# A two-layer decoder on one core: attention scores over a head's own 32 rows in the cross and late groups

## What was changed

In cross and late groups a score product contracts over the 32 rows of its own head alone, straight from `Kf`; the zero-padded copies of the keys are made for alibi groups only, in one place for all stages, and `Kf` has four buffers instead of two. A new function `both` issues the product of one maximum unit and the two products of one score unit one behind the other, and then their masks; for late groups the order of the maximum units' heads is changed, so that the three heads are different ones. Products and masks of a unit are separated in all three stages, so in alibi too the masks come behind all products of `both`. The cross mask of a maximum unit becomes one product of 308 columns. In late groups the sums of a stage are cut in two parts, with `both` between them. In alibi groups the third maximum unit of a quarter moves behind the sums.

```diff
     if kind == "late":
-        return [(g, [(t, 1, S, 0)]) for t in range(T) for g in range(GH)]
+        return [(g, [(t, 1, S, 0)]) for t in range(T) for g in (2, 3, 0, 1)]
...
-        Qr, Kf, Qf = sb("Qr", [P, NG, S], F16), sb("Kf", [P, 2, S], F16), sb("Qf", [P, NG, S], F16)
+        Qr, Kf, Qf = sb("Qr", [P, NG, S], F16), sb("Kf", [P, NG, S], F16), sb("Qf", [P, NG, S], F16)
...
+        def head(g):
+            return slice(32 * g, 32 * (g + 1))
...
                 for u in range(EXP_UNITS[ph]):
-                    if u == 2 and select:
-                        keys_alone(n + 2)
...
-            keys_alone(LATE)
-            pool.wait_ge(sm["down_ready"], B * EXPERTS)
-            keys_alone(LATE + 1)
             root("late", B - 1)
...
+            def max_products(n, u):
+                ph, b, i = group_of(n)
+                if u == 0:
+                    if ph == "alibi":
+                        pe.wait_ge(sm["alone_done"], n + 1)
+                    else:
+                        pe.wait_ge(sm["kf_done"], n + 1)
...
+                g, parts = max_units(ph)[u]
+                bank = take_bank(("max", n, u))
+                for e, (t0, tiles, w, c) in enumerate(parts):
+                    for t in range(t0, t0 + tiles):
+                        rows, keys = (slice(0, P), alone[:, n % NG, g]) if ph == "alibi" else (head(g), Kf[head(g), n % NG])
+                        last = nc.tensor.matmul(bank[:, c + (t - t0) * w:c + (t - t0 + 1) * w],
+                                                Qr[rows, i, t * P:(t + 1) * P], keys[:, 0:w],
+                                                start=(e == 0 and t == t0), stop=(ph == "late"), skip_group_check=True)
...
+            def max_masks(n, u):
...
+                elif ph == "cross":
+                    nc.tensor.matmul(bank[:, 0:T * C], ident16, pen[:, b].rearrange("p t c -> p (t c)"),
+                                     start=False, stop=True, skip_group_check=True).then_inc(sm["a_ready"], 1)
...
+            def score_products(n, u):
...
+                for e, (k, q0, c) in enumerate(key_stages(ph)[u // 2]):
+                    for h in range(2):
+                        g = 2 * (u % 2) + h
+                        rows, keys = (slice(0, P), alone[:, n % NG, g]) if ph == "alibi" else (head(g), Kf[head(g), n % NG])
+                        last = nc.tensor.matmul(pair_bank[0:m, use % 2, h, c:c + S - q0], keys[:, k * P:k * P + m],
+                                                Qf[rows, i, q0:S], start=(e == 0), stop=(ph == "late"),
+                                                skip_group_check=True)
...
+            def both(m, mj, me, n, j, e):
...
+                for u, _ in us:
+                    max_products(m, u)
+                for v, _ in es:
+                    score_products(n, v)
+                for u, _ in us:
+                    max_masks(m, u)
+                for v, _ in es:
+                    score_masks(n, v)
...
             def step(n):
...
+                    both(m, mj, 0, n, j, 0)
+                    if group_of(n)[0] == "late":
+                        if m < end:
+                            maxima(m, mj, first=1, last=2)
+                        if j == 0 and n + 2 < end:
+                            select_k(n + 2)
+                        for s in done:
+                            sum_values(of, s, last=1)
+                        if j == 3 and n + 1 < end:
+                            turn_maxima(n + 1, min(n + 3, end))
+                        both(m, mj, 2, n, j, 1)
+                        for s in done:
+                            sum_values(of, s, first=1)
+                        if m < end:
+                            maxima(m, mj, first=3)
+                    else:
+                        both(m, mj, 1, n, j, 1)
+                        if j == 0 and n + 2 < end:
+                            select_k(n + 2)
+                        if j == 3 and n + 1 < end:
+                            turn_maxima(n + 1, min(n + 3, end))
+                        for s in done:
+                            sum_values(of, s)
+                        if m < end:
+                            maxima(m, mj, first=2)
```

More of the change, by code:

```diff
@@ L316, in decoder @@
         sums = sb("sums", [P, S])
-        Qr, Kf, Qf = sb("Qr", [P, NG, S], F16), sb("Kf", [P, 2, S], F16), sb("Qf", [P, NG, S], F16)
+        Qr, Kf, Qf = sb("Qr", [P, NG, S], F16), sb("Kf", [P, NG, S], F16), sb("Qf", [P, NG, S], F16)
         Mneg = sb("Mneg", [P, 2, T, P], F16)
         probs = sb("probs", [P, 10, 2 * S])
[L322 to L329, removed]
+        alone = probs[:, 6:10].bitcast(F16).rearrange("p a b -> p (a b)").rearrange("p (i g s) -> p i g s", i=NG, g=GH)
+        def head(g):
+            return slice(32 * g, 32 * (g + 1))
         diag = sb("diag", [P, 8, 2, P])
@@ L502, in keys_alone @@
             def keys_alone(n):
-                kw = C if group_of(n)[0] == "cross" else S
                 pool.wait_ge(sm["kf_done"], n + 1)
                 nc.gpsimd.tensor_tensor(
-                    alone_of(n)[:, :, 0:kw], Kf[:, n % 2, 0:kw].unsqueeze(1).to_broadcast([P, GH, kw]),
-                    c16[:, K_HEAD:K_HEAD + GH].unsqueeze(2).to_broadcast([P, GH, kw]), ALU.mult)\
+                    alone[:, n % NG], Kf[:, n % NG].unsqueeze(1).to_broadcast([P, GH, S]),
+                    c16[:, K_HEAD:K_HEAD + GH].unsqueeze(2).to_broadcast([P, GH, S]), ALU.mult)\
                     .then_inc(sm["alone_done"], 1)
@@ L524, in step @@
                     root(*norm)
-                select = n + 2 < chain_end(n)
                 if ph != "late":
-                    if select:
+                    if n + 2 < GROUPS:
                         keys_alone(n + 2)
@@ L679, in take_k @@
                 act.wait_ge(sm["ksel_ready"], n + 1)
-                nc.scalar.activation(Kf[:, n % 2, 0:kw], sel_bank[:, 0:kw], ACT.Identity,
+                nc.scalar.activation(Kf[:, n % NG, 0:kw], sel_bank[:, 0:kw], ACT.Identity,
                                      bias=qconst[:, NG:NG + 1]).then_inc(sm["kf_done"], 1)
@@ L1057, in take_k @@
                 dve.wait_ge(sm["ksel_ready"], n + 1)
-                nc.vector.tensor_tensor(Kf[:, n % 2], sel_bank[:], keypos[:], ALU.add).then_inc(sm["kf_done"], 1)
+                nc.vector.tensor_tensor(Kf[:, n % NG], sel_bank[:], keypos[:], ALU.add).then_inc(sm["kf_done"], 1)
             def maxima(n, j, first=0, last=None):
@@ L1489, in select_k @@
                 products(sel_bank[:, 0:kw], pairs, sm["ksel_ready"])
-            def maxima(n, j, first=0, last=None):
+            def max_products(n, u):
                 ph, b, i = group_of(n)
-                if j == 0 and first == 0:
-                    pe.wait_ge(sm["alone_done"], n + 1)
+                if u == 0:
[3 more added lines that the diff above has]
+                        pe.wait_ge(sm["kf_done"], n + 1)
@@ new lines, in max_products @@
+                if ph == "late":
+                    last.then_inc(sm["a_ready"], 1)
+            def max_masks(n, u):
+                ph, b, i = group_of(n)
+                bank = ring_bank[:, RING["max", n, u] % 2]
+                if ph == "alibi":
+                    for t, _, w, c in max_units(ph)[u][1]:
+                        last = nc.tensor.matmul(bank[:, c + t * P:c + w], ident16, c16[:, K_MASK:K_MASK + w - t * P],
+                                                start=False, stop=True, skip_group_check=True)
+                    last.then_inc(sm["a_ready"], 1)
+                elif ph == "cross":
+                    nc.tensor.matmul(bank[:, 0:T * C], ident16, pen[:, b].rearrange("p t c -> p (t c)"),
+                                     start=False, stop=True, skip_group_check=True).then_inc(sm["a_ready"], 1)
@@ L1513, in turn_maxima, with maxima @@
+            def maxima(n, j, first=0, last=None):
+                for u, _ in chunk(max_units(group_of(n)[0]), MAX_CHUNK[group_of(n)[0]], j)[first:last]:
+                    max_products(n, u)
+                    max_masks(n, u)
             def turn_maxima(n, others):
@@ L1520, in turn_maxima @@
                 last.then_inc(sm["mt_ready"], 1)
-            def scores(n, j, first=0, last=None):
[L1523 to L1545, removed]
@@ new lines, in score_products @@
+            def score_products(n, u):
+                ph, b, i = group_of(n)
+                if u == 0:
+                    pe.wait_ge(sm["qfin_done"], n + 1)
+                use = units_before(n) + u
+                pe.wait_ge(sm["s_free"], use + 1)
+                m = C if ph == "cross" else P
+                for e, (k, q0, c) in enumerate(key_stages(ph)[u // 2]):
[5 more added lines that the diff above has]
+                                                skip_group_check=True)
+                if ph == "late":
+                    last.then_inc(sm["s_ready"], 1)
@@ new lines, in score_masks @@
+            def score_masks(n, u):
+                ph, b, i = group_of(n)
```

(53 more changed lines are left out.)

## The computation

```python
# "alibi": causal self-attention with a linear position bias
scores = einsum('bhqd,bhkd->bhqk', q, k) / sqrt(8) + bias          # 512 x 512 per head
probs  = softmax(where(causal, scores, -inf)); out = probs @ v
# "cross": 77 context tokens, masked per batch
scores = where(mask == 0, -inf, einsum(q, k) / sqrt(8)); out = softmax(scores) @ v   # 512 x 77 per head
# "late": softmax over all 512 keys first, causal mask after it
alpha = softmax(einsum(q, k) / sqrt(8)); alpha = where(causal, alpha, 0); out = alpha @ v
```

## Where the time went without the edit

| what | value |
|---|---|
| median of 3 runs | 989.88 us (987.9 to 990.19) |
| the profiled execution's own time | 986.61 us |
| its span | 984.5 us |
| busy, share of the span | PE 86%, PEld 44%, DVE 70%, ACT 56%, POOL 39% |
| granted TensorE clock, mean | 0.958 |
| chain that ended last | PE 59%, DVE 21%, ACT 8%, issue 5%, POOL 5% |

### Profiler output for the unedited kernel

One profiled execution on the slowest core, in us unless ns is written; L12 is line 12 of the kernel. 1 busy time (PEld: TensorE's weight loads), 2 busy tenths in 40 slices (PEclk: granted clock), 3 DMA queues, 4 the chain that ended last, 5 costly groups with the idle time before them and its releaser, 6 DMA issues.

```text
span 984.5 us, 17746 instructions
## 1 busy us (share of the span) xinstructions
PE 844.6 (86%) x7045; PEld 430.0 (44%) x7045; DVE 684.8 (70%) x1534; ACT 549.6 (56%) x797; POOL 386.9 (39%) x411
## 2 busy tenths in 40 slices
PE   2699999999889878999988799989989897999655
PEld 1245555555555445555655333333333332333324
DVE  4777777776565557888898777777777744446597
ACT  3255555565666554545553366656657476678444
POOL 2334344442244452200010556565756540522654
PEclk9999999999999999999998799999999899999857
DMA  9000000001000000000000000000000000000001
GB/s 279 31 1 2 1 1 2 1 1 50 1 2 2 1 1 1 1 1 2 1 1 1 1 2 1 1 1 2 1 1 1 1 1 1 0 0 1 0 1 44
DMA packets 3905, 10.97 MB, mean 11 GB/s; under 512 B 1110, under 2 KB 1622, under 8 KB 3491
## 3 DMA queue, kind: packets, MB, share of 16 engines
q1 hardware_dynamic: 3824, 9.83, 3.1%
HBM read 8.78 MB, written 1.05 MB: 10 GB/s over the span
## 4 chain that ended last, share of the span: by engine, by line
PE 59%; DVE 21%; ACT 8%; issue 5%; POOL 5%; DMA 1%; SPq 0%; POOLq 0%; DVEq 0%; ACTq 0%
PE sum_bank L1585 13%; PE ring_bank L1503 10%; PE pair_bank L1362 8%; DVE Mneg L1067 7%; PE pair_bank L1536 6%; PE sum_bank L1362 4%; PE sel_bank L1362 4%; PE ring_bank L1362 4%; ACT probs L697 2%; POOL ex L491 2%; DVE stats L930 2%; ACT O L649 1%; PE ring_bank L1594 1%; POOL probs L558 1%; PE pair_bank L1766 1%
## 5 line engine op out<-in xcount | busy, mean ns | idle before, releaser
L1067 DVE TENSOR_REDUCE Mneg<-ring_bank 128x1 f16<-128x512 f32 (+3 forms) x576 | 313.0, 577 | 97.3 <-PE ring_bank L1503 59.6
L697 ACT ACTIVATE probs<-pair_bank 128x1024 f32<-128x1024 f32 (+2 forms) x256 | 240.4, 969 | 119.0 <-PE pair_bank L1536 54.1
L506 POOL TENSOR_TENSOR probs<-Kf,c 128x2048 f16<-128x2048 f16 (+1 forms) x32 | 68.8, 2151 | 179.3 <-DVE Kf L1058 118.1
L550 POOL TENSOR_TENSOR diag<-probs,seen 128x256 f32<-128x256 f32 x128 | 92.7, 729 | 95.2 <-ACT probs L697 94.2
L1503 PE MATMUL ring_bank<-stage,Qr 128*128 128x512 f16 x256 | 97.7, 402 | 28.0 <-DVE Mneg L1067 20.5
L1503 PE MATMUL ring_bank<-probs,Qr 128*128 128x77 f16 (+4 forms) x512 | 99.2, 256 | 20.3 <-DVE Mneg L1067 13.3
L1585 PE MATMUL sum_bank<-probs,Vone 128*9 128x128 f32 (+4 forms) x1024 | 90.3, 436 | 1.5 <-ACT probs L697 1.0
L483 POOL TENSOR_TENSOR rstd<-rstd,half 128x4 f32<-128x4 f32 x24 | 24.3, 1012 | 148.8 <-DVE rstd L942 148.6
L755 ACT ACTIVATE probs<-pair_bank 128x512 f32<-128x512 f32 x72 | 42.6, 594 | 62.3 <-PE pair_bank L1362 62.3
L1536 PE MATMUL pair_bank<-Qf,stage 128*128 128x512 f16 x256 | 76.6, 384 | 0.5 <-ACT probs L697 0.5
L506 POOL TENSOR_TENSOR stage<-Kf,c 128x2048 f16<-128x2048 f16 x16 | 57.6, 3600 | 45.2 <-PE sum_bank L1362 31.3
(11 more groups left out here) (279 smaller groups left out, 1704.7 us busy)
## 6 DMA issues: line engine op xcount, KB each, us to landing
stage<-w_split_dram SPq DMA_DIRECT2D x1, 2304.0 KB, 15.3
w<-w_down_dram SPq DMA_DIRECT2D x1, 1152.0 KB, 5.0
x<-x_in_dram SPq DMA_DIRECT2D x4, 256.0 KB, 3.8
out_dram<-x SPq DMA_DIRECT2D x4, 256.0 KB, 2.1
c<-k_dram SPq DMA_DIRECT2D x1, 641.0 KB, 6.2
diag<-pen_in_dram SPq DMA_DIRECT2D x1, 616.0 KB
w<-penT_in_dram SPq DMA_DIRECT2D x1, 616.0 KB
we<-w_slots_dram SPq DMA_DIRECT2D x1, 576.0 KB, 16.2
```

What stands on the lines that cost most here:

```text
L506: nc.gpsimd.tensor_tensor(alone_of(n)[:, :, 0:kw], Kf[:, n % 2, 0:kw].unsqueeze(1).to_broadcast([P, GH, kw]), c16[:, K_HEAD:K_HEAD + GH].u ...
L550: nc.gpsimd.tensor_tensor(diag[:, u], probs[:, u].rearrange("p (r c) -> p r c", r=2)[:, :, k * P:(k + 1) * P], seen[:].unsqueeze(1).to_bro ...
L697: nc.scalar.activation(probs[:parts, (i * units + u) % slots].rearrange("p (a b) -> p a b", a=2)[:, :, 0:width], pair[:, :, 0:width], ACT. ...
L1067: last_part = nc.vector.tensor_reduce(Mneg[:, i % 2, t:t + tiles, 32 * g + M_ROW], bank[:, c:c + tiles * w].rearrange("p (t k) -> p t k", ...
```

## A guess before measuring

TensorE, busy 229 of 254 us in late, was taken to set that stage by its order and length. From 989.9 us, 19 for late and 2 for cross (21), alibi zero, gave about 969 us, 8 times in 10 between 942 and 992.

## Measured

Run time went up by 4.0%.

The change made the kernel slower: 1028.92 us (median of 4 runs, 1023.28 to 1029.65) against 988.89 us before (median of 4), ratio 1.0397 with a 95% interval of 1.0352 to 1.0442. The profiled execution took 1029.53 us, its span is 1027.7 us, and the mean granted clock of TensorE is 0.894 (0.958 before).

A forecast was written before the change was run, and what follows sets the result against it.

The forecast's parts named there:

- strongest rival: Late: trios do not overlap but shape changes are still paid, 0.4 over 64 quarters, about 1016 us; slower given 0.16.
- The forecast for cross: Cross: 130 us on 16 groups, 8.1 each; shorter products, masks staying and shape changes added, counted as 2 us gained.
- The 3.35 us for a quarter of a late group: Late: one quarter of a group was said to repeat every 3.35 us, from 675.64 to 678.99.
- A trio takes about 0.3 us: Late: a maximum product and two score products side by side take 0.3 us instead of 0.645, weight loads included.
- Late gains 19 us: Late: a net saving of 0.3 us per quarter over 64 quarters makes 19 us.
- 0.69 saved a quarter: Late: two trios per quarter at 0.3 us instead of 0.645 each save about 0.69 us.
- 0.4 for changes of shape: Late: two more gaps per quarter for changes of array shape, judged by an existing gap of 0.22, cost 0.4 us.
- Alibi: zero: Alibi, 180 us: products stay and the first maximum is handed over later, at a cost of zero.
- TensorE alone is full: Alibi: TensorE, not VectorE, is full, 167 against 133 us busy, so the later hand-over costs zero.

## Afterwards

### Why the prediction was wrong

The prediction was 969 us, faster by 21; the kernel took 1028.9, slower by 40. Cross alone lost 39 us where 2 of gain were forecast.

**The main cause is TensorE's granted clock in cross.** With 32-row products side by side it fell from 0.98 to 0.68 over the stage, in long stretches to 0.50, and cross went from 109.3 to 148.4 us. Two runs show it. With cross back on 128 rows and everything else of the change kept, its clock was 0.96 and the kernel took 994.1 us instead of 1028.9. And with six useless 128-row products added to every cross group, the 32-row ones kept, the clock was 1.00 and the kernel took 1008.0 us: 21 us faster by doing more. Of the 39 us, 5 are the new order (masks behind the products, a maximum unit's mask as one product of 308 columns): with 128 rows everywhere, the new order kept in cross and late, and a clock of 1.00, cross took 114.3 us against 109.3 before. The other 34 (148.4 less 114.3) go with the clock. Why the clock falls with 32 rows is not settled: with the products on one strip, one behind the other, it still fell, to 0.82 over the stage. Side by side saved cross next to nothing even at full clock: three groups took 22.2 us (7.48, 6.30 and 8.41), and the same three on 128 rows in the same order 22.4.

**The step that failed was to sum durations of rows at the clock of the kernel before.** The prediction took every product at the length it had at full clock, and had no term for the clock and no rival that lowers it, though it took the 128 rows from all score products of cross. Its strongest rival, products that do not overlap while the shapes must be paid, has the wrong mechanism: they overlap, in late and in cross, where a maximum product and both score products of a unit start within 0.02 us of each other (264.64 to 264.66 us). The forecast for cross was also read off the wrong stretch: the 130 us from 220 to 350 us begin with 27 us of alibi, and cross itself took 109.3 us, 6.8 a group and not 8.1. The 3.35 us for a quarter of a late group is one quarter's, and a group of 15.16 us makes 3.79 on the mean. The sum uses neither figure.

**"A trio takes about 0.3 us": right.** The three products of a trio (one for a maximum, two for scores) start at one time in late, and the next work follows 0.32 us later, the change of shape included. With the 128 rows and the key copies gone, a late group at full clock is 1.71 us shorter (15.80 against 14.09, both in the new order).

**"Late gains 19 us": near at full clock, in part by luck, and not in the stage.** A group without extra work went from 15.16 to 14.09 us, an estimated 17 us over 16 groups; it may be high, since two groups with a batch's extra work, at a clock of 1.00 in both kernels, gained only 0.48 each (17.63 to 17.15 and 15.86 to 15.38). The forecast was 0.69 saved a quarter less 0.4 for changes of shape, 0.3. Measured, a quarter saved 0.43 with the changes of shape in it, and the new order, which had no term, cost 0.16: two terms were off and nearly made up for each other. The stage gained 3.6 (254.4 to 250.8) while its clock fell to 0.91: in the 100 us from 720 us on with a clock of 1.00 the gain is there; at the start (0.91 up to 672 us), from 672 to 720 us (0.86) and at the end (0.68) it is given back. What is lost there, some 13 us by that estimate, is worked out as the difference and was not isolated by a run with the clock held in late.

**"Alibi: zero": wrong by 7 us (202 to 209).** No product was removed there, yet the masks moved behind the scores and the third maximum behind the sums, and VectorE's waits for maximum products rose from 14.1 to 38.9 us over the stage. VectorE then frees the banks later, and TensorE's weight loads waited 31.4 us for them. The step that failed was that TensorE alone is full, so that a later hand-over to VectorE is free. With alibi back in the old order and cross on 128 rows those waits were 16.0 and 9.0 us (14.1 and 9.0 before), and the 14 groups behind the first took 182.52 us, where they took 187.88 in the changed kernel and 182.54 before. So 5.3 of the 7 are the order; most of the rest lies in the first group, whose length differs from kernel to kernel (10.85 to 13.23 us) and not with the order.

**What is left.** With 32 rows in late groups alone and alibi in its old order the kernel takes 990.3 us, ratio 0.9989 (0.9950 to 1.0029): the parts that lose are undone, but what late gains is eaten by the clock (0.92 in late, and one more fall in cross, 118.8 us against 114.3) and by the new order, which costs cross 5 us and late 0.64 a group.

### What to carry to other kernels

Before a change that gives TensorE less of the array to fill, look at stretches where it already waits, and put a term into the sum for half the clock over the stretches that follow; compare the granted clock by stage before the durations. Packing products paid here in late, whose clock stayed at 0.92 (11 us over the whole kernel with the order held, the key copies gone included); in cross it saved next to nothing even at full clock, 22.2 against 22.4 us for three groups. And change the order of hand-overs in a run of its own: here three stages got a new order along with the packing, and it cost about 5 us in cross, 7 to 10 in late (261.4 against 254.4 us for the stage on 128 rows; 0.64 a group over 16 groups, an estimate) and 5.3 in alibi.

### What the runs showed of the hardware that was not expected

Adding 96 products of 128 rows and 512 columns to a stage made it shorter, 148.4 to 129.0 us, by keeping the clock at 1.00. A stretch of 24 us in which TensorE was busy nine tenths of the time, on products of 32 to 128 rows, ran at 0.50 all through; the clock came back behind a run of 128-row, 512-column projections. And with 32-row products issued one behind the other on a single strip the clock over the stage was 0.82 in the one trace taken, where the same products side by side had 0.68.
